# Attention plus a gated feed-forward on eight cores: projection matmuls re-paced, K/V/Q weights cast straight into slots, norm steps on chunk pairs

**Profiler page.** One profiled execution on the slowest core, in us unless ns is written; L12 is line 12 of the kernel. 1 busy time (PEld: TensorE's weight loads), 2 busy tenths in 40 slices (PEclk: granted clock), 3 DMA queues, 4 the chain that ended last, 5 costly groups with the idle time before them and its releaser, 6 DMA issues.

```text
span 1844.4 us, 34395 instructions; the slowest of 8 cores (1837.6 to 1844.4 us)
## 1 busy us (share of the span) xinstructions
PE 1586.8 (86%) x11827; PEld 532.9 (29%) x12032; DVE 932.6 (51%) x1595; ACT 1178.4 (64%) x1377; POOL 80.4 (4%) x141
## 2 busy tenths in 40 slices
PE   5982799999899899999999999999989999797564
PEld 2440233333223223222322232223222322232221
DVE  1330133333645683468346834683468346825746
ACT  0000366667787789768976897689768976895030
POOL 1000012121000000000000000000000000000000
PEclk9995899999999999999999999999999999999777
DMA  9999931123132323234432132223221123113211
GB/s 148 126 119 128 207 84 44 44 87 115 47 82 91 104 70 92 82 125 138 138 125 104 70 92 81 103 70 92 82 103 69 69 81 104 47 64 120 92 46 46
DMA packets 33956, 172.11 MB, mean 93 GB/s; under 512 B 4160, under 2 KB 4160, under 8 KB 20544
## 3 DMA queue, kind: packets, MB, share of 16 engines
q0 software_dynamic: 13136, 67.12, 17.7%
q1 hardware_dynamic: 20656, 102.78, 16.5%
HBM read 178.27 MB, written 39.85 MB: 118 GB/s over the span
## 4 chain that ended last, share of the span: by engine, by line
PE 64%; DVE 12%; issue 10%; ACT 7%; DMA 4%; another core or an unknown queue 2%; DVEq 0%; ACTq 0%; POOL 0%; POOLq 0%; SPq 0%
PE psg L293 38%; PE pspv L326 11%; PE psa L310 6%; ACT pb L388 5%; PE psb L310 5%; PE psden L333 4%; DMA ws<-wsc 2%; DVE xka L542 2%; DVE xra L542 1%; DVE tb L487 1%; DVE scr L521 1%; DVE tb L490 1%; DMA ws<-wts 1%; DVE scr L535 1%
## 5 line engine op out<-in xcount | busy, mean ns | idle before, releaser
L388 ACT ACTIVATE pb<-psa 128x1024 bf16<-128x1024 f32 x512 | 525.5, 1026 | 296.6 <-PE psa L310 291.3
L388 ACT ACTIVATE pb<-psb 128x1024 bf16<-128x1024 f32 x512 | 524.6, 1025 | 0.0
L293 PE MATMUL psg<-xra,ws 128*128 128x512 bf16 x1152 | 292.7, 394 | 136.9 <-DMA ws<-wsc 53.4
L326 PE MATMUL pspv<-pb,vtb 128*32 128x512 bf16 x4096 | 319.0, 388 | 7.4 <-DVE pvs L488 7.3
L310 PE MATMUL psb<-qa,ktb 64*128 64x512 bf16 x1024 | 198.0, 381 | 24.5 <-ACT pb L388 23.5
L310 PE MATMUL psa<-qa,ktb 64*128 64x512 bf16 x1024 | 201.7, 390 | 11.3 <-ACT pb L388 6.4
L333 PE MATMUL psden<-pb,one 128*32 128x512 bf16 x2048 | 201.9, 384 | 0.0
L293 PEld LDWEIGHTS psg<-xra,ws 128*128 128x128 bf16 x1216 | 108.4, 100 | 315.5 <-issue 219.4
L487 DVE COPY tb<-psden 64x512 f32<-64x512 f32 x64 | 44.4, 693 | 243.8 <-PE psden L333 243.1
L293 PE MATMUL psg<-qa,ws 128*128 128x512 bf16 x484 | 127.3, 397 | 35.2 <-DVE mean L503 20.0
L293 PE MATMUL psg<-xka,ws 128*128 128x512 bf16 x607 | 146.8, 380 | 3.2 <-issue 2.2
(11 more groups left out here) (65 smaller groups left out, 1490.7 us busy)
## 6 DMA issues: line engine op xcount, KB each, us to landing
ws<-wsc SPq DMA_DIRECT2D x82, 1024.0 KB, 5.2
y<-xh SPq DMA_DIRECT2D x32, 512.0 KB, 5.9
outh<-outb POOLq DMA_DIRECT2D x32, 512.0 KB, 3.1
wsc<-wts POOLq DMA_DIRECT2D x7, 2048.0 KB, 128.6
xb<-xh POOLq DMA_DIRECT2D x8, 1024.0 KB, 11.5
ws<-wts POOLq DMA_DIRECT2D x4, 1024.0 KB, 29.8
kdr<-kst POOLq DMA_DIRECT2D x32, 128.0 KB, 2.1
vdr<-kst POOLq DMA_DIRECT2D x32, 128.0 KB, 2.3
```

The source lines that it names most:

```text
L293: m = e.matmul(G[b][:, :], lhsT, rhs, start=(k == 0), stop=(k == 7), skip_group_check=True)
L326: e.matmul(PV[32 * q:32 * q + 32, :], VTB[:, at:at + 32], pb(2 * b + i)[:, 512 * (q % 2):512 * (q % 2) + 512], start=(kt == 0), stop=(kt = ...
L388: e.activation(pb(2 * b + i), SC[i][:, :], AF.Exp, scale=SCALE).then_inc(s_exp, 1)
```

**Starting point.**

| | before |
|---|---|
| median time | 1844.82 us |
| the profiled execution: time, span | 1845.89 us, 1844.4 us |
| TensorE (PE) busy | 1586.8 us, 86% |
| ScalarE (ACT) busy | 1178.4 us, 64% |
| VectorE (DVE) busy | 932.6 us, 51% |
| first 100 us: PE busy, DMA share | 79.1 us, 1.00 |
| 100 to 215 us: PE busy, DMA share, granted clock | 60.1 us, 0.98, 0.75 |
| 1020 to 1210 us: PE, ACT, DVE busy, clock | 175.1, 150.5, 110.0 us, 0.97 |
| 1700 to 1845 us: PE, DVE busy, clock | 76.8, 91.9 us, 0.76 |

**Computes.**

```python
# x: 16 sequences x 2048 tokens x 1024; 16 heads of 64
q, k, v = x @ Wq, x @ Wk, x @ Wv                  # per head
attn = softmax(q @ k.T / (64 * 64 * 16))
x = layernorm(x + (attn @ v) @ WO)
prev = shift_by_one_token(x)                      # zero at the start
xr = mu_r * x + (1 - mu_r) * prev
xk = mu_k * x + (1 - mu_k) * prev
out = sigmoid(xr @ W_r.T) * (square(relu(xk @ W_k.T)) @ W_v.T)
x = layernorm(x + out)
```

**Modification.**

- The prologue makes K of all four tiles first, then V, then Q. Six weight halves (K, V, Q) are cast into slots; each is then written from its slot to the bfloat16 copy (`keep`). Only WO, r, k and v are still cast DRAM to DRAM, k and v after the first Q.
- `lay` spreads the 44 groups of a unit at one pace from block 2.7 of the unit to block 2.7 of the next, in place of a stretch for each kind.
- The statistics are evacuated as groups are, right when they end. Centre, scale and difference work in place on pairs of chunks; the difference goes to `OUTB`. All r mixtures come before the k mixtures; the first r matmuls wait for one chunk each, and k for the last k mixture.
- The spills of K and V move from GpSimd's DMA queue to SyncE's.

```diff
-def spread(fill, groups, start, end):
+def lay(fill, groups, start, end):
     total = 8 * len(groups)
+    at = lambda i: int(start + (end - start) * i / total)
+    for n, g in enumerate(groups):
+        k0 = 0
+        while k0 < 8:
+            k1 = k0 + 1
+            while k1 < 8 and at(8 * n + k1) == at(8 * n + k0):
+                k1 += 1
+            fill.setdefault(at(8 * n + k0), []).append((g, k0, k1))
+            k0 = k1
...
-    pre = kv0[0][0] + kv0[1][0] + kv0[0][1] + kv0[1][1]
-    pre += kv0[2][0] + kv0[2][1] + kv0[3][0] + kv0[3][1]
+    pre = [g for tb in range(NT) for g in kv0[tb][0]] + [g for tb in range(NT) for g in kv0[tb][1]]
...
+        start = base + (8 if u == 1 else LAG)
...
+        if u < NU - 1:
+            lay(fill, wo + q[:1] + st1 + q[1:] + rkv, start, base + BT + LAG)
+        elif u < NU:
+            lay(fill, wo + st1, start, start + 17.5)
+            lay(fill, rkv, start + 28, base + BT)
...
+        todo = [("centre", p, 1, op) for op in pairs]
+        for op in pairs:
+            todo += [("scale", p, 1, op), ("diff", p, op), ("mixr", p, op)]
+        if p < NU - 1:
+            tokens(todo[:4], at, at + 1)
+            tokens(todo[4:], at + 2, begun["r", p, 0])
+            tokens([("mixk", p, op) for op in pairs], begun["r", p, 0] + 1, begun["r", p, 0] + 4)
...
-                    elif kind == "r" or kind == "k":
-                        e.wait_ge(s_dve, T.of("dve", "mixed", g[1]))
+                    elif kind == "k":
+                        e.wait_ge(s_dve, T.of("dve", "mixk", g[1], 7))
...
+                    if kind == "r" and g[2] == 0:
+                        e.wait_ge(s_dve, T.of("dve", "mixr", g[1], k))
...
+                    e.wait_ge(s_dve, T.of("dve", "mixk", p, oc))
                     e.activation(ch(OUTB, oc), bank(("r", p, oc)), AF.Exp,
...
+            cast_half(4)
+            cast_half(5)
+            cast_matrix(WO)
+            cast_matrix(FR)
+            load_x("xka", NT, "kv0", 2, 3, 1)
+            load_x("rg", NT + 1, "kv0", 3, 3, 1)
+            load_x("xra", NT + 2, "q", 0, 7)
+            cast_matrix(FK)
+            cast_matrix(FV)
```

More of the change, by code:

```diff
@@ L22 @@
 NA = NU * BT
+LAG = 2.7
 SCALE = 1.0 / 65536.0
@@ L56, in make_plan @@
         first += k + v
[L57 to L67, removed]
+    lay(fill, first, 0, BT + 8)
     for u in range(1, NU + 1):
         p, base = u - 1, u * BT
+        start = base + (8 if u == 1 else LAG)
         wo = [("wo", p, oc) for oc in range(8)]
         st1 = [("m1", p), ("s1", p)]
-        st2 = [("m2", p), ("s2", p)]
         if p:
@@ L77, in make_plan @@
         rkv = [(n, p, oc) for n in "rkv" for oc in range(8)]
[L78 to L89, removed]
-        else:
[L91 to L98, removed]
@@ L99, in make_plan @@
-    end = max(max(fill), max(vec)) + 1
-    done = {g: b for b in fill for g, k0, k1 in fill[b] if k1 == 8}
+        if u < NU - 1:
[3 more added lines that the diff above has]
+            lay(fill, rkv, start + 28, base + BT)
+        else:
+            lay(fill, wo, base + 3, base + 13)
+            lay(fill, st1, base + 14, base + 16)
+            lay(fill, rkv, base + 17, base + 41)
+            lay(fill, [("m2", p), ("s2", p)], base + 42, base + 44)
@@ new lines, in make_plan, with tokens @@
+    begun, done = {}, {}
+    for b in sorted(fill):
+        for g, k0, k1 in fill[b]:
+            begun.setdefault(g, b)
+            done[g] = b
+    def tokens(todo, start, end):
+        for i, t in enumerate(todo):
+            vec.setdefault(start + i * (end + 1 - start) // len(todo), []).append(t)
+    for p in range(NU):
+        pairs = range(0, 8, 2)
+        at = done["s1", p]
+        act.setdefault(at + 1, []).append(("rstd", p, 1))
+        todo = [("centre", p, 1, op) for op in pairs]
[5 more added lines that the diff above has]
+            tokens([("mixk", p, op) for op in pairs], begun["r", p, 0] + 1, begun["r", p, 0] + 4)
+        else:
+            tokens(todo[:4], at, at)
+            tokens(todo[4:], at + 1, at + 1)
+            tokens([("mixk", p, op) for op in pairs], at + 1, at + 1)
+        at = done["s2", p]
+        act.setdefault(at + 1, []).append(("rstd", p, 2))
+        todo = [("scale", p, 2, op) for op in pairs]
+        if p < NU - 1:
+            tokens([("centre", p, 2, op) for op in pairs], at + 1, at + 2)
+            tokens(todo, at + 3, at + 9 if p < NU - 2 else at + 6)
+        else:
+            tokens([("centre", p, 2, op) for op in pairs], at, at)
+            tokens(todo, at + 1, at + 1)
@@ L107, in make_plan @@
     for p in range(NU):
-        b = 0
+        first, last = done["r", p, 0], done["v", p, 7]
         for oc in range(8):
[L110 to L113, removed]
+            act.setdefault(done["r", p, oc], []).append(("gate_e", p, oc))
+            for i, step in enumerate(("gate_l", "gate_x")):
+                b = max(first + 1 + (2 * oc + i) * (last - 2 - first) // 16, done["r", p, oc] + (p < NU - 1))
+                assert b <= done["v", p, oc] - (p < NU - 1)
                 act.setdefault(b, []).append((step, p, oc))
-            assert b <= done["v", p, oc]
+    end = max(max(fill), max(vec), max(act)) + 1
     return pre, fill, vec, act, end
@@ L138 @@
 USE = {w: i for i, w in enumerate(USES)}
+CAST = 6
 ENDS_USE = {weight_use(g): g for g in STREAM if weight_use(g)}
@@ L226, in build_nc @@
         bank = lambda g: G[BANK[g]][:, :]
+        pair_of = lambda ln, j, back=0: (
+            bass.AP(Y1, j * YS + 4 - back, [[NCH * YS, 128], [YS, 2], [1, QT]]) if ln == 1 else
+            bass.AP(OUTB, j * QT, [[NCH * QT, 128], [QT, 2], [1, QT]]))
+        twice = lambda t: bass.AP(t, 0, [[QT, 128], [0, 2], [1, QT]])
         x_tile = lambda u: bass.AP(xh, u * 128 * NCH * QT, [[NCH * QT, 128], [1, NCH * QT]])
@@ L230, in build_nc @@
         KV0_X = ("xra", "xb", "xka", "rg")
-        KV1_X = ("xra", "xka", "rg", "xb")
+        KV1_X = ("xka", "rg", "xra", "xb")
         q_x = lambda u: "xra" if u == 0 else "xb"
@@ L248, in group @@
                     if use is not None:
-                        if USE[use] < 4:
-                            e.wait_ge(s_wf[USE[use]], 16)
+                        if USE[use] < CAST:
+                            e.wait_ge(s_wf[USE[use] % 4], 16 * (USE[use] // 4 + 1))
                         else:
-                            e.wait_ge(s_w[USE[use] % 4], 16 * (USE[use] // 4))
+                            e.wait_ge(s_w[USE[use] % 4], T.of("w", USE[use]))
                     if kind in ("kk0", "kv0"):
@@ L255, in group @@
                     elif kind in ("kk", "kv"):
-                        e.wait_ge(s_x[KV1_X[g[1]]], 32)
+                        e.wait_ge(s_x[KV1_X[g[1]]], T.of("x", "kv", NT + g[1]))
                     elif kind == "q":
@@ L367, in extra @@
                     e.wait_ge(s_group, T.of("group", "r", p, oc))
-                    if p and oc % 2 == 0:
-                        e.wait_ge(s_out[oc // 2], 16 * p)
+                    e.wait_ge(s_dve, T.of("dve", "mixk", p, oc))
                     e.activation(ch(OUTB, oc), bank(("r", p, oc)), AF.Exp,
@@ L420, in evacuate @@
                 kind = g[0]
-                if kind in ("m1", "s1", "m2", "s2", "r"):
+                if kind == "r":
                     return
                 e.wait_ge(s_group, T.of("group", *g))
+                if kind in ("m1", "m2"):
+                    e.wait_ge(s_dve, T.now("dve"))
+                    e.tensor_copy(MEAN[:, :], bank(g)).then_inc(s_dve, T.inc("dve", "ev", *g))
+                    own("ev", *g)
+                    e.tensor_tensor(VAR[:, :], MEAN[:, :], MEAN[:, :], ALU.mult
+                                    ).then_inc(s_dve, T.inc("dve", "mean2", g[1], kind))
+                if kind in ("s1", "s2"):
+                    e.wait_ge(s_dve, T.now("dve"))
+                    e.tensor_tensor(VAR[:, :], bank(g), VAR[:, :], ALU.subtract
+                                    ).then_inc(s_dve, T.inc("dve", "ev", *g))
+                    T.at["dve", "var", g[1], int(kind[1])] = T.now("dve")
                 if kind == "kk0":
@@ L451, in evacuate @@
                     _, p, oc = g
-                    if oc < 2:
-                        own("mixed", p)
-                    else:
+                    if oc >= 2:
                         own("kact", p, oc - 2)
+                    elif p:
+                        own("y2", p - 1, 6 + oc)
                     e.tensor_single_scalar(SCR[oc % 2][:, :], bank(g), 0.0, ALU.max
@@ L498, in step @@
                                     ).then_inc(s_dve, T.inc("dve", "ao", *a))
[L499 to L511, removed]
                 elif what == "centre":
                     p, ln, op = a
[L514 to L522, removed]
+                    e.wait_ge(s_dve, T.now("dve"))
+                    e.tensor_tensor(pair_of(ln, op), pair_of(ln, op), twice(MEAN), ALU.subtract
```

(86 more changed lines are left out.)

**Outcome.** Change in run time: -4.6%.

The changed kernel takes 1760.2 us (1760.09 and 1760.30) against 1844.52 us before: a ratio of 0.9541, with a 95% interval of 0.9518 to 0.9564.

What follows compares the result with a forecast made beforehand. The prediction took TensorE's order of work to bound the kernel nearly throughout, standing still for weights at the start. Its terms summed as 1845 - 57 - 28 - 8 = 1752 us, between 1722 and 1780.

Steps and rivals of the forecast that it cites:

- the start: Up to the first scores: Q's weights cast straight into slots K's weights leave, ending waits for weights; 57 us less.
- the units with attention: From 290 to 1640 us: nearly all waits for the mean and finished mixtures go; together 28 us less.
- the end: At the kernel's end: k's mixture moves behind r's, so r's early matmuls overlap four VectorE passes; 8 us less.
- The step that failed: At the start: the casts of k and v move behind, needed only a unit later; no cost given.
- the mechanism forecast: Units with attention: evacuating statistics as they end and releasing r chunk by chunk remove about 28 us of waits.
- the even pace: Units with attention: an even pace leaves most of the 23.0 us of waits for exponentials.
- What was feared for a slower end: ScalarE gates wait for k's mixtures, early output projection stalls: 16 us in each of seven units, 1864 us; chance 0.02.

**Why the prediction was right, and which terms were not.**

The time predicted was 1752 us with a range of 1722 to 1780; measured were 1760.2 us. It was right by a sum in which two errors offset each other: the start gave some 31 us less than forecast, the units with attention some 23 us more. That the sum came within 8 us is therefore partly luck.

**The main cause of the gain** lies in units 1 to 6, which took 1058.9 us in place of 1110.4: 51.5 of the 85.9 us between the two profiled spans. The start gave 59.0 us, but unit 0 behind it lost 33.2, so 25.8 us are left of it; the end gave 8.6 us.

**The start: 57 us forecast, 59.0 us measured, less a new wait of 31.7 us.** The prediction took 57 us off, because Q's weights come straight into slots and not behind the full DMA engines. That term was right: the first scores start at 147.5 and not at 206.5 us. With the start changed alone, the kernel before fell from 1845.3 to about 1819 us only, because unit 0 lost 32.9 us again.

**The step that failed:** the casts of the k and v weights, moved behind the first Q, were judged by when their results are needed, a unit later. They also fill the DMA engines just when the first spill (a store of a K or V piece of the second sequence) goes out. That spill took 39.5 us to land, and TensorE stood 31.7 us behind its buffer. With those casts issued only at the last spill, the wait was 1.1 us and the kernel took 1729.0 us, 31 us less than with the change as it was made. Moving the spills back to GpSimd's queue left 26.1 us of the wait; and where the casts had been moved, the one spill beside them took 51.7 us, though the load ahead of it in its queue had landed in 6.5 us. So it is mainly the traffic of the casts and not the choice of queue; a queue with no large transfer in it was not tried.

**Units 1 to 6: 28 us forecast, 51.5 us measured.** The mechanism forecast did act: the waits for the mean (20.7 us) are gone, and of the 9.8 us for the mixtures 0.3 us are left. All waits of TensorE there fell from 69.1 to 35.1 us. The term left out the clock, which in the kernel before fell to 0.50 after a wait of 3.36 us and so charged it nearly twice; over these units it rose from 0.98 to 1.00, and TensorE's busy time fell by about 19 us. The term also put the even pace at nothing.

- Undoing the pace alone costs 19.6 us of these units: waits for the squared k rise from 6.8 to 13.0 us and those for exponentials from 13.2 to 22.8 us.
- Evacuating the statistics early, alone on the kernel before, gives 15.9 us and not the some 40 that were expected of wait and clock together. Waits for exponentials grew from 17.4 to 30.0 us.
- Putting k's mixtures back ahead of r, with r waiting for all of them and for the last column, at the even pace, costs 55.4 us: all that these units had gained. VectorE is then busy 11.8 of 12 us ahead of r.

So the parts do not add up one by one: the even pace brings r closer to the statistics, and it pays only because k's mixtures were moved out of that stretch. What the chunk-pair operations are worth by themselves was not tried, nor late statistics at the even pace.

**The end: 8 us forecast, 8.6 us measured.** The wait for the last unit's mixtures went from 27.5 us to 17.9 us in four pieces, one per chunk pair.

**What was feared for a slower end** did not come. No wait for an attention output shows ahead of the output projection in units 1 to 6, and ScalarE's gates waited 1.1 us in all for k's mixtures.

**What to carry to other kernels.**

When a transfer is moved off the path, ask what else will be moving at its new time, and not only when its result is needed: a small store with a short double buffer behind it stopped TensorE for 31.7 us beside 4 MB of casts. A wait of some microseconds on TensorE should be priced with the clock that falls after it, read from the same trace. When an even pace pulls a consumer nearer to its producer, move whatever the first consumer does not need out of the gap, and test the two edits together as well as apart.

**What the runs showed of the hardware that was not expected.**

A 128 KB spill lands in 1.9 us in the median of the changed kernel, and took 39.5 us while the DMA engines were 0.90 busy, mostly with casts and a tile load of GpSimd's queue. A subtraction or multiplication in float32 over a pair of chunks (128x1024) took 1.22 us in place. The two single ones before took 0.69 us each, but overlapped in part: two in a row took 1.29 us. That is a small part of the change: VectorE's busy time over the whole span was 932.6 us before and 927.3 us after.
